# Routing weights of the experts spread from on-chip memory, and fewer unread matmuls around the first input

### What does this kernel compute?

```python
h = L0_tok(x)                       # patches @ W.T + b
h = h + L0_attn(layernorm(h))
h = h + L0_ffn(layernorm(h))        # the mixture of experts
h = h + L1_attn(layernorm(h)); h = h + L1_ffn(layernorm(h))

def L0_ffn(x, Wg, bg, W1, b1, W2, b2):          # E = 8 experts, K = 2
    gate_scores = einsum('bsd,ed->bse', x, Wg) + bg
    topk_scores, topk_idx = top_k(gate_scores, K)
    topk_probs = softmax(topk_scores)
    combine = sum(topk_probs[..., None] * one_hot(topk_idx, E), axis=-2)
    out = 0
    for e in range(E):
        h = relu(x @ W1[e].T + b1[e])
        y = h @ W2[e].T + b2[e]
        out = out + combine[..., e:e + 1] * y
    return out
```

### What does the change do?

The copy in device memory is gone. SyncE now issues eight transfers for each pair, one per expert: each reads one partition of `comb_t` (392 values, 1,568 bytes) 64 times over and writes it to 64 partitions of one expert of `g_moe`. ScalarE may overwrite `comb_t` once all eight transfers of the pair before have landed; before, once its copy in device memory had. In SyncE's order, `spread_comb` of pair 0 follows the last `read_ctx`; before, the write to device memory stood ahead of that read and the spread behind it.

The unread matmuls around the first input go from 13, 6, 0, 1 to 10, 2, 3, 0: those ahead of its first third, ahead of its second, ahead of its last, and between that and the turn of the tokens (`h0_turn`).

```diff
-        comb_dram = nc.dram_tensor("comb_scratch", (NP, EXPERTS, PAIR), F32, kind="Internal").ap()
...
-            def write_comb(j):
+            def spread_comb(j):
 
                 at_least(sp, S["comb_stored"], j + 1)
-                sp.dma_start(comb_dram[j], comb_t[:, :]).then_inc(S["comb_kept"], 16)
-
-            def spread_comb(j):
-
-                sp.wait_ge(S["comb_kept"], 16 * (j + 1))
-                for r in range(2):
-                    src = comb_dram[j].rearrange("(q r) t -> r q t", r=2)[r].partition_broadcast(C)
-                    sp.dma_start(g_moe[j][r * C:(r + 1) * C, :, :], src).then_inc(S[f"comb_ld{j}"], 16)
+                for e in range(EXPERTS):
+                    q, r = e // 2, e % 2
+                    sp.dma_start(g_moe[j][r * C:(r + 1) * C, q, :],
+                                 comb_t[e:e + 1, :].unsqueeze(1).to_broadcast([1, C, PAIR])).then_inc(S[f"comb_ld{j}"], 16)
...
-                    (read_ctx, 3, 0), (write_ctx, 3, 3), (write_comb, 0), (read_ctx, 3, 1), (spread_comb, 0),
-                    (write_comb, 1), (spread_comb, 1), (write_comb, 2), (spread_comb, 2), (write_comb, 3),
+                    (read_ctx, 3, 0), (write_ctx, 3, 3), (read_ctx, 3, 1), (spread_comb, 0),
+                    (spread_comb, 1), (spread_comb, 2), 
                     (spread_comb, 3), (store_out, 0), (store_out, 1), (store_out, 2), (store_out, 3),
...
-                    (unread, 0), (unread, 0), (unread, 0), (unread, 0), (unread, 0), (unread, 0), (unread, 0), (unread, 0),
-                    (unread, 0), (unread, 0), (unread, 0), (unread, 0), (unread, 0), (tok_part, 0, 0, 2), (unread, 0),
-                    (unread, 0), (unread, 0), (unread, 0), (unread, 0), (unread, 0), (tok_part, 0, 2, 4),
-                    (tok_part, 0, 4, 6), (unread, 0), (h0_turn, 0), (unread, 0), (unread, 0), (unread, 0), (unread, 0),
+                    (unread, 0), (unread, 0), (unread, 0), (unread, 0), (unread, 0),
+                    (unread, 0), (unread, 0), (unread, 0), (unread, 0), (unread, 0),
+                    (tok_part, 0, 0, 2), (unread, 0), (unread, 0), (tok_part, 0, 2, 4),
+                    (unread, 0), (unread, 0), (unread, 0), (tok_part, 0, 4, 6), (h0_turn, 0), (unread, 0), (unread, 0), (unread, 0), (unread, 0),
...
             def store_comb(j):
 
                 act.wait_ge(S["comb_ready"], j + 1)
-                at_least(act, S["comb_kept"], 16 * j)
+                if j:
+                    act.wait_ge(S[f"comb_ld{j - 1}"], 16 * EXPERTS)
                 nc.scalar.activation(comb_t[:, :], bank[4][0:EXPERTS, 0:PAIR], ACT.Copy).then_inc(S["comb_stored"], 1)
...
                 if ep == 0:
-                    dve.wait_ge(S[f"comb_ld{j}"], 32)
+                    dve.wait_ge(S[f"comb_ld{j}"], 16 * EXPERTS)
```

More of the change, by code:

```diff
@@ L279, in vit_tower @@
              "pv_ready pv_kept back_ready ctx_norm ctx_wr0 ctx_wr1 ctx_ld00 ctx_ld01 ctx_ld10 ctx_ld11 wo_ready wo_sum wo_turned wo_added recip_done")
-        sems("xm_t xm_hi xm_split gate_ready gate_link gate_exp comb_ready comb_stored comb_kept ff1_ready "
+        sems("xm_t xm_hi xm_split gate_ready gate_link gate_exp comb_ready comb_stored ff1_ready "
              "relu_done ff2_ready prod_done prod_sum moe_ready moe_added")
```

### Where does the old version spend its time?

One profiled execution on the slowest core, in us unless ns is written; L12 is line 12 of the kernel. 1 busy time (PEld: TensorE's weight loads), 2 busy tenths in 40 slices (PEclk: granted clock), 3 DMA queues, 4 the chain that ended last, 5 costly groups with the idle time before them and its releaser, 6 DMA issues.

```text
span 238.8 us, 5292 instructions; the slowest of 8 cores (237.5 to 238.8 us)
## 1 busy us (share of the span) xinstructions
PE 232.6 (97%) x1846; PEld 174.0 (73%) x1846; DVE 168.1 (70%) x581; ACT 151.3 (63%) x462; POOL 66.9 (28%) x96
## 2 busy tenths in 40 slices
PE   7999999999999999999999989999999999999995
PEld 7886766667676666666757668669769759888994
DVE  0043797596779878986894645959876888897755
ACT  2003787777769875897455566576758854683950
POOL 6010010010010000299030042392284273534440
PEclk9999999999999999999999999999999999999999
DMA  6952600857711611413144727015024000000001
GB/s 132 306 200 53 174 5 21 220 152 230 213 46 38 160 46 42 118 50 101 45 127 111 142 61 137 0 8 133 1 40 101 0 0 3 1 3 0 17 4 50
DMA packets 12954, 19.65 MB, mean 82 GB/s; under 512 B 2488, under 2 KB 10336, under 8 KB 12416
## 3 DMA queue, kind: packets, MB, share of 16 engines
q1 hardware_dynamic: 12928, 19.31, 31.5%
HBM read 15.25 MB, written 4.06 MB: 81 GB/s over the span
## 4 chain that ended last, share of the span: by engine, by line
PE 90%; DMA 5%; DVE 3%; issue 1%; ACT 1%; SPq 0%; DVEq 0%; ACTq 0%
PE bank L545 70%; PE bank L687 10%; PE bank L635 3%; DMA x_px<-comb_scratch 3%; PE bank L711 3%; DMA comb_scratch<-comb_t 2%; PE bank L941 1%; PE bank L820 1%; PE bank L767 0%; DVE x_px L1555 0%; PE bank L627 0%; DVE x3b L1265 0%; DVE x L1265 0%; PE bank L840 0%; DVE ctx_sb L1265 0%
## 5 line engine op out<-in xcount | busy, mean ns | idle before, releaser
L1076 ACT ACTIVATE prob<-bank,nmax 98x196 f32<-98x196 f32 x128 | 52.8, 432 | 9.9 <-DVE nmax L1391 8.3
L1391 DVE TENSOR_REDUCE nmax<-bank 98x2 f32<-98x392 f32 x64 | 33.7, 555 | 8.1 <-PE bank L545 8.0
L687 PE MATMUL bank<-pack_tok,prob 98*98 98x98 f32 x256 | 28.9, 252 | 0.2
L545 PE MATMUL bank<-x_a,g_sb 64*98 64x196 f32 x256 | 28.0, 343 | 0.1
L687 PEld LDWEIGHTS bank<-pack_tok,prob 98*98 98x98 f32 x256 | 22.2, 127 | 7.9 <-issue 5.6
L1076 ACT ACTIVATION_READ_ACCUMULATOR prob<-bank,nmax 98x1 f32 x128 | 27.4, 214 | 0.0
L545 PEld LDWEIGHTS bank<-x_a,g_sb 64*98 64x98 f32 x256 | 19.1, 161 | 9.2 <-issue 8.3
L545 PE MATMUL bank<-prob_t,v_tok 98*64 98x392 f32 x128 | 24.4, 500 | 0.3 <-DVE ctx_sb L1265 0.2
L545 PE MATMUL bank<-x_in,w_hi 128*128 128x392 f32 x64 | 24.4, 382 | 0.1
L1130 ACT ACTIVATE hid<-bank,pack_late 128x392 f32<-128x392 f32 x32 | 17.0, 583 | 8.4 <-PE bank L545 8.3
L545 PE MATMUL bank<-x_in,w_lo 128*128 128x392 f32 x64 | 21.7, 340 | 0.0
(11 more groups left out here) (212 smaller groups left out, 495.6 us busy)
## 6 DMA issues: line engine op xcount, KB each, us to landing
x_px<-in_x_dram SPq DMA_DIRECT2D x3, 1176.0 KB, 8.3
ctx_scratch<-ctx_sb SPq DMA_DIRECT2D x16, 196.0 KB
ctx_r<-ctx_scratch SPq DMA_DIRECT2D x8, 392.0 KB, 3.8
x_px<-comb_scratch SPq DMA_DIRECT2D x4, 392.0 KB, 6.3
g_sb<-comb_scratch SPq DMA_DIRECT2D x4, 392.0 KB, 5.9
pack_experts<-in_experts_dram SPq DMA_DIRECT2D x1, 1536.0 KB, 9.0
x_px<-in_x_dram SPq DMA_DIRECT2D x3, 392.0 KB, 6.0
pack_setup<-in_setup_dram SPq DMA_DIRECT2D x1, 645.0 KB, 9.6
```

Of the source, the lines that this page charges most:

```text
L545: return nc.tensor.matmul(o, l, r, start=start, stop=stop)
L687: last = nc.tensor.transpose(bank[PT_BANK[t % 2]][0:CH, q * CH:(q + 1) * CH], p[:, 4 * hh + q, tc * CH:(tc + 1) * CH], ident[0:CH, 0:CH])
L1076: last = nc.scalar.activation(prob[c][0:CH, n * TOK:(n + 1) * TOK], bank[b][0:CH, i * TOK:(i + 1) * TOK], ACT.Exp, bias=nmax[c][:, n:n + 1 ...
L1391: V.tensor_reduce(nmax[c][:, n:n + 3:2], bank[slot_banks("q", j, s // 2)[k % 2]][0:CH, 0:PAIR].rearrange("p (n t) -> p n t", n=2), AX_X, A ...
```

### What were the times without the change?

| what | us |
|---|---|
| kernel, median of 3 runs (lowest to highest) | 240.11 (240.01 to 240.54) |
| the profiled execution: its time | 240.62 |
| the profiled execution: span of the slowest core (all cores) | 238.8 (237.5 to 238.8) |
| TensorE matmul busy | 232.6 (97%) |
| VectorE busy | 168.1 (70%) |
| ScalarE busy | 151.3 (63%) |
| GpSimd busy | 66.9 (28%) |

### What was predicted before the run?

TensorE, busy for 97% of the span, was taken as the bound. The start's 1.3 us and the experts' 0.6 us gave 240.1 - 1.3 - 0.6 = 238.2 us, range 237.2 to 241.5, chance of faster 0.57.

### What happened to the run time?

Change in run time: +27.0%.

The changed kernel takes 304.9 us (median of 4 runs, 304.43 to 306.22) beside 240.28 us (240.01 to 240.54) for the kernel before: a ratio of 1.2697, 95% interval 1.2668 to 1.2726. The profiled execution has a span of 302.9 us on its slowest core (300.1 to 302.9 on the eight), 64.1 us more than before, and every core shows a granted TensorE clock of about 0.90 instead of 1.0.

A forecast was written before the change was run, and what follows sets the result against it.

The forecast's parts named there:

- The start: Token path ahead of the first input's last third: starts four unread products earlier, about 1.4 us at 0.37 us each; 1.3 us counted.
- The one product between the input and the turn of the tokens: The twentieth unread product, behind the first input's last third: it covered a wait for ScalarE, so dropping it brings nothing.
- The experts: Pair 0's weights: the new transfers land about 1 us earlier and close most of TensorE's 0.92 us loss, a gain of 0.6 us.
- if they move their bytes at the old rate: Condition on the experts' gain: the eight new transfers of a pair keep the byte rate of the two before.
- The later pairs were said to have slack: Experts, pairs after pair 0: they have slack, so no gain was counted for them.
- TensorE's gap of 0.92 us: Experts, pair 0: all that TensorE loses to waiting for the weights; the new transfers close most of it, 0.6 us.
- The way to slower: Reads of one partition not side by side: 3.72 us per transfer, 30 us a pair, kernel near 300 us; chance 35%.
- the 12 KB copy: The small copy of pair 0's weights to device memory, 3.72 us, taken as the price of each of the eight transfers.

### Why was the prediction wrong?

**The main cause.** Each transfer of the change reads one partition of on-chip memory 64 times, 98 KB in all, and the sources of all eight, partitions 0 to 7, give them at 27 GB/s: eight times 100,352 bytes in 29.7 us, 3.7 us each. The two reads from device memory took 8.1 us for the same bytes. With 16 source partitions for each expert instead of one (and the larger writes of VectorE and ScalarE that fill them), the kernel took 240.4 us instead of 304.9 us, and one transfer landed 2.7 us after its issue instead of 12.2. With one source partition for each expert as before, but in partitions 0, 4, 8 to 28, the eight took 16.1 us and the kernel 249.4 us in one execution. So most of the slowdown comes not from the reading of one partition 64 times but from eight sources that are neighbours. The Trainium skill, "SBUF — State Buffer", section "Door 1: The DMA port swizzle", has 27.6 GB/s measured for partitions 0 to 3; the trace agrees, with 27.0 GB/s for the eight transfers.

**The start, four products at 0.37 us, counted as 1.3 us: right in kind, too large.** With the unread products changed alone, the kernel took 239.5 us beside 240.4 us, a gain of 0.8 us. Four times 0.37 us is 1.5 us, of which 1.4 was written and 1.3 counted. The price of 0.37 us came from a group of six in a row. In the traces before and after, the first group of unread products ends 0.8 us earlier with three products fewer; the rest, one product fewer but cut into more groups between the input's thirds, gains nothing more. The one product between the input and the turn of the tokens was to bring nothing when left out, and that is so: TensorE now idles there for 0.59 us, waiting for ScalarE.

**The experts, a gain of 0.6 us "if they move their bytes at the old rate": this is the step that failed.** The price of a row was taken from its size and number, which the change leaves alone, and not from where it is read. The condition was stated, and nothing in the trace before supported it: no transfer there reads one partition over and over. Instead of landing 1 us earlier, pair 0's weights came 19 us later. The later pairs were said to have slack; with 29.7 us for each pair instead of 8.1 none had. TensorE's gap of 0.92 us ahead of pair 0's late products, which the step was to close, was not safe either. Five of the eight cores show one of 0.7 to 1.0 us before, and with the start alone changed it was gone on the slowest core and left on two others, with 0.2 and 0.6 us. So the detour through device memory cost next to nothing.

**The way to slower, 35%, near 300 us: this is what happened, in size.** It said that reads of one partition may not go side by side, and that each of the eight transfers then takes 3.72 us, as the 12 KB copy did. That number met the 3.7 us of a 98 KB transfer by chance, since it priced something else; but the sums built on it came close. Pair 0's products were to come 20 us late and each later pair's 15 us more: the first products of the four pairs came 19, 36, 51 and 63 us late. The mechanism holds in part. With one partition read 64 times by each transfer, but other partitions as sources, the eight took 16.1 or 18.1 us instead of 29.7 us, so the limit is not that of one partition: neighbours share it. And the later pairs were to be held up by the tile that may not be overwritten, which is a share only: with tiles of their own for neighbouring pairs the kernel still took 292.6 us in one execution, so this wait is 12 us, and the rest of the delay is that four spreads of 30 us do not fit into stages of 11 to 16 us (the distances between the pairs' reads before). The fault was in the weights: a mechanism with a stated price got 35%, an unsupported "at the old rate" 57%, and the range covered only the latter.

**Not foreseen: the clock.** TensorE has nothing to do from 139.5 to 160.3 us. Its granted clock is 1.00 up to 143 us, 0.50 (the lower of its two levels, 1.2 instead of 2.4 GHz) from 144 to 163 us, and 1.00 again from 164 us. The group of 16 matmuls behind the gap takes 4.53 us instead of 2.85 us, and in the stretch of each later pair the clock is down again (0.78, 0.80 and 0.84 on average). TensorE's busy time is 239.5 us. The same matmuls at an undisturbed clock take 230.8 us in the kernel with the unread products changed alone, and 231.6 and 232.2 us in those with eight reads from device memory and with 16 source partitions. So the lower clock makes the work itself 7 to 9 us longer.

**The books.** The span grew by 64.1 us: TensorE's idle time by 57.2 us (63.4 against 6.2), its busy time by 6.9 us. Measured against the kernel with the unread products changed alone, that is 8.7 us for the clock, less 1.8 us for the five unread products.

### What carries over to other kernels?

A DMA that spreads one row over many partitions is not priced by its bytes and its issues alone, but by where its source lies. Eight rows in neighbouring partitions of on-chip memory were one slow source; the same rows in device memory were read here more than three times as fast, so the detour paid. Where a spread from on-chip memory is wanted, copy the row to several partitions with a compute engine first (16 gave back the rate). If each row has one partition, do not put rows that are read at the same time side by side: eight rows took 16.1 us four partitions apart (0 to 28) instead of 29.7 us, and a larger distance was no better (18.1 us with steps of 16). And before a small gap (0.9 us) is attacked, look at whether all cores have it, and at what else the new path could cost.

### What did the runs show of the hardware?

- Eight transfers of 98 KB, each from one partition of on-chip memory: 29.7 us with the sources in partitions 0 to 7 (27 GB/s), 18.1 us in partitions 0, 16, 32 and so on (44 GB/s), 16.1 us in partitions 0, 4, 8 to 28 (50 GB/s). The last two are from one execution each. With 16 source partitions for each transfer a transfer landed 2.7 us after its issue, and the DMA engines moved 150 to 168 GB/s while nothing else was under way.
- A DMA engine's busy share says little of bytes: 0.68 to 0.79 in the stretches at 25 to 41 GB/s, and 0.59 at 122 GB/s (with 16 source partitions, from 130 to 140 us).
- The queue blocks its issuer: after three quick issues, SyncE needed 2.7 to 3.9 us for each further one, where a whole transfer takes 3.7 us.
- TensorE's granted clock fell to 0.50 (1.2 GHz) in a gap in which it had nothing to do, and a group of 16 matmuls behind the gap took 4.53 us instead of 2.85 us.
